# Splitting the cross-attention weights piece by piece within the first cross batch

### Which function is being tuned?

```python
x = _layernorm(x + _L0_attn_ref(x, ...))                        # 16 heads of 32
x = _layernorm(x + _L0_xattn_ref(x, ctx_1024, ctx_1024, Wq, Wk, Wv, Wo))
x = _layernorm(x + _L0_ffn_ref(x, Wr, W1, b1, W2, b2))          # top 2 of 8

def _L0_xattn_ref(query, key, value, Wq, Wk, Wv, Wo):           # 16 heads of 64
    q, k, v = heads(query @ Wq), heads(key @ Wk), heads(value @ Wv)
    scores = q @ k.T / sqrt(64), with -inf where |i - j| > 128
    return merge(softmax(scores) @ v) @ Wo
```

### Which lines change?

The block that split the weights is gone. Its memsets and masks move to the start of GpSimd's work in the cross block. The splitting becomes 32 steps `("w", ...)`, each a high half on ScalarE and a low half on VectorE for 512 columns: 8 among the steps that prepare batch 0, 24 within batch 0. Batch 0 comes out of the loop, and TensorE waits for each piece before it uses it. The identity and the inputs' tile `xs` are now allocated outside both attentions; the identity is the one of self attention, and the first inputs are loaded ahead with three of the weights. The low halves lie over the raw weights, and Wo is loaded whole.

```diff
-        with ExitStack() as sctx:
-            raw_o = sctx.enter_context(nc.sbuf_tensor("c_raw_o", [P, PAIRS // 2, D], F32))
...
-            @block.gpsimd
-            def _(pool):
...
-                i, tiles, where = pieces[1]
-                pool.wait_ge(w_in[1], 16)
-                pool.wait_ge(w_hi, 2)
-                pool.tensor_tensor(wl[i][:, tiles, :], where, fp(wh[i][:, tiles, :]), ALU.subtract)
-
-            @block.vector
-            def _(dve):
-                for n in (0, 2, 3, 4):
...
-            @block.scalar
-            def _(act):
-                for n, (i, tiles, where) in enumerate(pieces):
-                    act.wait_ge(w_in[n], 16)
-                    act.activation(wh[i][:, tiles, :], where, ACT.Copy, scale=D2 ** -0.5 if n == 0 else 1.0).then_inc(w_hi, 1)
...
+def piece(name, *at):
+    return ("w", name) + at
+
+
+def with_pieces(order, after):
+
+    return [st for step in order for st in [step] + after.get(step, [])]
+
+
+V_PIECES = [[piece(2, c, k) for k in range(KT)] for c in range(2)]
+FIRST_PIECES = {("nx", 3): V_PIECES[0], ("nprj", 0): [piece(0, 1), piece(1, 1)]}
+BODY_PIECES = {("prj", m): [piece(0, m + 1), piece(1, m + 1)] for m in range(1, PAIRS - 1)}
+BODY_PIECES |= {("T", m, 0): [piece(3, m - 1)] if m else V_PIECES[1] for m in range(PAIRS)}
+BODY_PIECES |= {("nprj", 0): [piece(3, PAIRS - 1)]}
+FIRST_ACT2, FIRST_DVE2 = [[piece(0, 0), piece(1, 0)] + with_pieces(st, FIRST_PIECES) for st in (FIRST_ACT2, FIRST_DVE2)]
+ACT2_0, DVE2_0 = [with_pieces(st, BODY_PIECES) for st in (ACT2, DVE2)]
+SPLITS = [st for st in FIRST_ACT2 + ACT2_0 if st[0] == "w"]
...
+        def at_piece(tiles, step):
+
+            i = step[1]
+            if i < 2:
+                return tiles[i][:, :, step[2] * P:(step[2] + 1) * P]
+            return tiles[2][:, step[3], step[2] * 512:(step[2] + 1) * 512] if i == 2 else tiles[3][:, step[2], :]
...
+            sp.dma_start(raw[3][:, :, :], weights[3].rearrange("(t p) n -> p t n", p=P)).then_inc(w_in[3], 16)
...
+                    if kind == "w":
+                        act.wait_ge(w_in[i], 16)
+                        act.activation(at_piece(wh, step), at_piece(raw, step), ACT.Copy, scale=D2 ** -0.5 if i == 0 else 1.0).then_inc(s["w_hi"], 1)
...
             body(-1, FIRST_ACT2)
-            with act.Fori(0, B - 1) as b:
+            body(0, ACT2_0)
+            with act.Fori(1, B - 1) as b:
                 body(b, ACT2)
...
+            dve.wait_ge(s["made"], 2)
...
+                    if kind == "w":
+                        dve.wait_ge(s["w_hi"], SPLITS.index(step) + 1)
+                        low, whole, high = at_piece(wl, step), at_piece(raw, step), fp(at_piece(wh, step))
+                        if i == 0:
+                            dve.scalar_tensor_tensor(low, whole, D2 ** -0.5, high, ALU.mult, ALU.subtract).then_inc(s["w_lo"], 1)
+                        else:
+                            dve.tensor_tensor(low, whole, high, ALU.subtract).then_inc(s["w_lo"], 1)
...
+                split = {("nprj", 0): piece(1, 0), ("nv", 0): V_PIECES[0][-1]} if first else {}
+                if isinstance(b, int) and b == 0:
+                    split = {("prj", m): piece(1, m) for m in range(1, PAIRS)} | {("y", m): piece(3, m) for m in range(PAIRS)}
+                    split |= {("v", 1): V_PIECES[1][-1]}
                 for step in order:
                     kind, i = step[:2]
+                    if step in split:
+                        pe.wait_ge(s["w_lo"], SPLITS.index(split[step]) + 1)
...
+        ahead = [(xs[:, 0, :, :], x1[1].rearrange("(t p) d -> p t d", p=P), xs_in),
+                 (xs[:, 1, :, :], a["ctx_1024"][0].rearrange("(t p) d -> p t d", p=P), xs_in)]
+        ahead += [(raw[i][:, :, :], cross_weights[i].rearrange("(t p) n -> p t n", p=P), w_in[i]) for i in range(3)]
```

More of the change, by code:

```diff
@@ L187, with self_attention @@
 assert USES_BODY % RBANKS == 0
-def self_attention(nc, x, gamma, beta, weights, biases, rope, x1, ahead):
+def self_attention(nc, x, gamma, beta, weights, biases, rope, x1, ident, ahead):
     with ExitStack() as ctx:
@@ L208, in self_attention @@
         bias = [sb(f"a_bias{i}", [P, D]) for i in range(4)]
-        ident = sb("a_ident", [P, P])
         identb = sb("a_identb", [P, P], BF16)
@@ L787 @@
 assert USES_BODY2 % RBANKS2 == 0
+def piece(name, *at):
[10 more added lines that the diff above has]
+SPLITS = [st for st in FIRST_ACT2 + ACT2_0 if st[0] == "w"]
+assert SPLITS == [st for st in FIRST_DVE2 + DVE2_0 if st[0] == "w"] and len(SPLITS) == len(set(SPLITS)) == 4 * PAIRS
 class Ring2:
@@ L815, in freed, with cross_attention @@
         return self.use(step) + SLOTS2[step[0]] - 1 + RBANKS2
-def cross_attention(nc, x1, context, weights, x2, x2T, pooled_out, raw, w_in):
+def cross_attention(nc, x1, context, weights, x2, x2T, pooled_out, ident, xs, raw, w_in, xs_in):
     with ExitStack() as ctx:
@@ L831, in banks @@
             return [ctx.enter_context(nc.psum_tensor(f"{name}{i}", [P, 512], F32)) for i in range(n)]
-        xs = sb("c_xs", [P, 2, T, D])
+        wl = [sb(f"c_wl{i}", [P, KT, EMBED], F32R) for i in range(3)]
+        with nc.sbuf_tensor("c_raw3", [P, PAIRS, D], F32) as wo:
+            raw = raw + [wo]
+        wl += [sb("c_wl3", [P, PAIRS, D], F32R)]
         inTh = sb("c_inTh", [P, 2, KT, L], F32R)
@@ L841, in cross_attention @@
         probs = [sb(f"c_probs{j}", [P, T, L]) for j in range(2)]
[L844 to L848, removed]
+        wh = [sb(f"c_wh{i}", [P, KT, EMBED], F32R) for i in range(3)] + [sb("c_wh3", [P, PAIRS, D], F32R)]
         identb = sb("c_identb", [P, P], BF16)
@@ L862, in cross_attention @@
         S_ps, R_ps, Y_ps = banks("c_S", 2), banks("c_R", RBANKS2), banks("c_Y", 2)
-        names = ["xs_in", "acc_in", "out_done", "outT_done", "pooled_done", "s_ready", "max_ready", "exp_done", "norm_ready",
+        names = ["acc_in", "out_done", "outT_done", "pooled_done", "s_ready", "max_ready", "exp_done", "norm_ready",
                  "r_ready", "r_dve", "p_hi", "qk_hi", "x_hi", "v_hi", "xt_hi", "low_ready", "o_hi", "o_lo",
-                 "y_ready", "y_dve", "stat", "rstd_ready", "out_ready", "own_dve", "own_pool", "stood"]
+                 "y_ready", "y_dve", "made", "w_hi", "w_lo", "stat", "rstd_ready", "out_ready", "own_dve", "own_pool", "stood"]
         s = {n: sem("c_" + n) for n in names}
+        s["xs_in"] = xs_in
         def rows_of(tensor, b):
@@ L1000, in _ @@
         def _(pool):
+            for m in (identb[:, :], far[:, 0, :], far[:, 1, :]):
+                last = pool.memset(m, 0.0)
+            last.then_inc(s["made"], 1)
+            pool.memset(half[:, :], -0.5)
+            pool.memset(minus[:, :], -1.0)
+            for m in (acc[:, :, :], mv[:, :, :], rstd[:, :]):
+                pool.memset(m, 0.0)
+            pool.wait_ge(s["made"], 1)
+            for m in (identb,):
+                pool.affine_select(m[:, :], m[:, :], [[-1, P]], ALU.not_equal, 1.0, base=0, channel_multiplier=1)
+            pool.affine_select(far[:, 0, :], far[:, 0, :], [[-1, P]], ALU.is_ge, MASKED, base=0, channel_multiplier=1)
+            pool.affine_select(far[:, 1, :], far[:, 1, :], [[1, P]], ALU.is_ge, MASKED, base=0, channel_multiplier=-1).then_inc(s["made"], 1)
             pool.sem_inc(s["rstd_ready"], 1)
@@ L1153, in _ @@
             body(-1, FIRST_DVE2, OwnSteps())
-            with dve.Fori(0, B - 1) as b:
+            body(0, DVE2_0, OwnSteps())
+            with dve.Fori(1, B - 1) as b:
                 body(b, DVE2, OwnSteps(b))
@@ L1241, in _ @@
             body(-1, FIRST_PE2, True)
-            with pe.Fori(0, B - 1) as b:
+            body(0, PE2, False)
+            with pe.Fori(1, B - 1) as b:
                 body(b, PE2, False)
@@ L1758, in decoder_layer @@
     pooled = nc.dram_tensor("pooled", (P, KT, B + 1), F32).ap()
-    with nc.sbuf_tensor("c_raw", [P, 3, KT * EMBED], F32) as raw:
-        pass
     with ExitStack() as ctx:
-        w_in = [ctx.enter_context(nc.semaphore(f"c_w_in{i}")) for i in range(5)]
+        ident = ctx.enter_context(nc.sbuf_tensor("ident", [P, P], F32))
+        xs = ctx.enter_context(nc.sbuf_tensor("c_xs", [P, 2, T, D], F32))
+        with nc.sbuf_tensor("c_raw0", [P, KT, EMBED], F32) as wq, nc.sbuf_tensor("c_raw1", [P, KT, EMBED], F32) as wk, \
+                nc.sbuf_tensor("c_raw2", [P, KT, EMBED], F32) as wv:
+            raw = [wq, wk, wv]
+        w_in = [ctx.enter_context(nc.semaphore(f"c_w_in{i}")) for i in range(4)]
+        xs_in = ctx.enter_context(nc.semaphore("c_xs_in"))
         cross_weights = [a["L0_xattn_W" + c] for c in "qkvo"]
-        ahead = [(raw[:, i, :].rearrange("p (t n) -> p t n", t=KT), cross_weights[i].rearrange("(t p) n -> p t n", p=P), w_in[i])
-                 for i in range(3)]
+        ahead = [(xs[:, 0, :, :], x1[1].rearrange("(t p) d -> p t d", p=P), xs_in),
+                 (xs[:, 1, :, :], a["ctx_1024"][0].rearrange("(t p) d -> p t d", p=P), xs_in)]
```

(5 more changed lines are left out.)

### What does the profiler show before the change?

How to read it: one execution, slowest core, us unless ns; L and a number is a source line. 1 busy time by engine, 2 the same in 40 slices (tenths; PEclk the granted TensorE clock), 3 DMA queues, 4 the chain that set the end, 5 groups by cost and what they waited for, 6 DMA issues and landing times. The chain is left out here.

```text
span 3626.1 us, 70543 instructions
## 1 busy us (share of the span) xinstructions
PE 3439.2 (95%) x24247; PEld 3051.9 (84%) x24247; DVE 1780.4 (49%) x3006; ACT 1560.1 (43%) x3695; POOL 1246.0 (34%) x1751
## 2 busy tenths in 40 slices
PE   6999999995999999999999959999999999999998
PEld 5888888884888888888888859989998988988987
DVE  5676666765555555555555542332224343334241
ACT  2444444443555555555555542332224343334331
POOL 3545555552344444444444411121112121111111
PEclk8999999996999999999999979999999999999999
DMA  2010000003100110010100031321113332224221
GB/s 83 24 35 29 23 35 35 35 29 126 38 35 31 38 40 29 35 40 29 40 29 35 30 127 53 110 86 52 52 52 139 109 139 93 102 90 144 98 98 44
DMA packets 97818, 225.77 MB, mean 62 GB/s; under 512 B 7792, under 2 KB 8048, under 8 KB 97776
## 3 DMA queue, kind: packets, MB, share of 16 engines
q1 hardware_dynamic: 83952, 174.89, 13.5%
q0 software_dynamic: 13824, 50.34, 3.9%
HBM read 165.40 MB, written 59.80 MB: 62 GB/s over the span
## 5 line engine op out<-in xcount | busy, mean ns | idle before, releaser
L48 PE MATMUL e_H<-e_xh,e_w1h 128*128 128x256 f32 x2048 | 582.7, 285 | 25.4 <-DVE e_xl L1662 13.0
L1574 ACT ACTIVATE e_hf<-e_H,e_b1cur 128x256 f32<-128x256 f32 x512 | 214.5, 471 | 907.1 <-PE e_H L50 906.5
L50 PE MATMUL e_H<-e_xh,e_w1l 128*128 128x256 f32 x2048 | 582.4, 284 | 0.0
L49 PE MATMUL e_H<-e_xl,e_w1h 128*128 128x256 f32 x2048 | 582.3, 284 | 0.0
L1637 DVE TENSOR_TENSOR e_hl<-e_hf,e_hh 128x512 fp32r<-128x512 f32 x256 | 165.8, 689 | 838.3 <-ACT e_hh L1580 838.3
L48 PEld LDWEIGHTS e_H<-e_xh,e_w1h 128*128 128x128 f32 x2048 | 395.7, 193 | 33.3 <-issue 15.9
L48 PE MATMUL e_Y<-e_w2h,e_hh 128*128 128x512 f32 x1024 | 401.0, 392 | 2.9 <-DVE e_hl L1637 2.4
L49 PE MATMUL e_Y<-e_w2l,e_hh 128*128 128x512 f32 x1024 | 400.5, 391 | 0.0
L49 PEld LDWEIGHTS e_H<-e_xl,e_w1h 128*128 128x128 f32 x2048 | 395.7, 193 | 4.7
L50 PE MATMUL e_Y<-e_w2h,e_hl 128*128 128x512 f32 x1024 | 398.8, 389 | 0.0
L50 PEld LDWEIGHTS e_H<-e_xh,e_w1l 128*128 128x128 f32 x2048 | 395.6, 193 | 0.0
(11 more groups left out here) (219 smaller groups left out, 8544.3 us busy)
## 6 DMA issues: line engine op xcount, KB each, us to landing
e_raw<-in_L_ffn_W_dram SPq DMA_DIRECT2D x64, 1024.0 KB, 7.3
e_xraw<-x2T SPq DMA_DIRECT2D x32, 512.0 KB, 3.2
e_acc<-x POOLq DMA_DIRECT2D x32, 512.0 KB, 4.2
x<-e_acc POOLq DMA_DIRECT2D x32, 512.0 KB, 3.1
out_dram<-e_res POOLq DMA_DIRECT2D x32, 512.0 KB, 3.2
a_xs<-in_x_dram SPq DMA_DIRECT2D x17, 512.0 KB, 3.2
x<-c_acc SPq DMA_DIRECT2D x17, 512.0 KB, 2.8
x2T<-c_outT SPq DMA_DIRECT2D x17, 512.0 KB, 2.9
```

The source lines that it names most:

```text
L48: pe.matmul(out, sh, mh, start=first, stop=False)
L49: pe.matmul(out, sh, ml, start=False, stop=False)
L50: return pe.matmul(out, sl, mh, start=False, stop=last)
L1574: last = act.activation(hf[j][:, a, :], H_ps[2 * (c % 2) + j][:, a * L:(a + 1) * L], ACT.Gelu, bias=b1cur[:, FT * c + 2 * j + a:FT * c + 2 ...
```

### How fast was the old version?

| What | Before |
|---|---|
| Median of 3 runs | 3625.39 us (3622.73 to 3627.3) |
| The profiled execution's own time | 3627.64 us |
| Its span in the profile | 3626.1 us |
| TensorE (PE) busy | 3439.2 us, 95% |
| VectorE (DVE) busy | 1780.4 us, 49% |
| ScalarE (ACT) busy | 1560.1 us, 43% |
| GpSimd (POOL) busy | 1246.0 us, 34% |
| Granted TensorE clock, mean | 0.979 |

### What did the forecast say?

The prediction took TensorE to bound both stages. From 3625.4 us it took 24.6 for the earlier first projection and added 2 for new waiting in batch 0, giving 3603 us, range 3599 to 3609 us.

### Did it help?

Run time stayed within half a per cent, down by 0.48%.

| | Before | After |
|---|---|---|
| Median | 3625.39 us (3620.61 to 3627.3, 5 runs) | 3606.18 us (3605.72 to 3609.14, 5 runs) |
| Ratio after to before | | 0.9952, 95% interval 0.9939 to 0.9965 |
| Span of the profiled execution | 3626.1 us | 3604.4 us |
| TensorE, VectorE, ScalarE, GpSimd busy, us | 3439.2, 1780.4, 1560.1, 1246.0 | 3437.0, 1779.2, 1563.7, 1241.2 |

The kernel is 19.2 us faster. The busy times hardly changed: the same work is done, at another place.

The account below looks back on a forecast made before the run.

Parts of the forecast that it names:

- main term: Change of stage from self to cross attention: TensorE's first projection near 881.2 us against 905.79, 24.6 us earlier.
- what is given back: Batch 0 of cross attention: pieces stand ahead of maxima and exponentials, 0.1 to 0.4 us on each of eight pairs, about 2 us.
- TensorE bounds both sides: Self and cross attention: TensorE busy 68 of every 70 us in cross attention, so nearly every microsecond gained reaches the end.
- the masks' end and six operations of VectorE: Start of the cross stage: masks ready near 876.7 us, six 512-column operations of 0.69 us each, projection near 881.2 us.
- A load that fits on average: Batch 0: 24 pieces at about 0.60 us on ScalarE, 0.69 on VectorE, fit beside 40 and 39 busy of 70 us.
- the strongest way to the other side: Batch 0: VectorE and GpSimd slow each other, over 3 us lost on each of eight pairs, about 3626 us; given little chance.
- second term: New waiting in batch 0, added back against the gain: about 2 us over eight pairs.

### Why was the prediction right in the main term and short in what is given back?

The main cause of the outcome is that most of the weight splitting no longer stands ahead of TensorE's work. From the start of the stage to the first projection it took 31.4 us before and 6.1 us after, 25.2 us less. Since TensorE is busy for about 68 of 70 us in the batches behind, that shift reached the end, less what batch 0, the first of the 16 sequences, gave back: 3625.39 became 3606.18 us. With all 32 pieces ahead of the inputs, in the new block, the kernel took 3621.67 us, and the first projection came 24.2 us behind the stage's start. So about 7 us of the 25 came from the better form of the stage, whose parts no run took apart, and 18 from the overlap.

Point by point:

- The prediction said that TensorE bounds both sides and a shift of its first work carries to the end. This held: from the end of batch 0 to the last addition onto the output of cross attention it took 1119.6 us before and 1120.3 after, and from there to the end, the experts, 1515.6 and 1515.7.
- It said that the first projection comes 24.6 us earlier, from the masks' end and six operations of VectorE. Measured from the start of the stage it was 25.2 us. Right: the masks were ready 2.3 us behind the stage's start, as forecast, the six operations took 3.69 us in place of the forecast's six times 0.69, and the projection came 0.14 us behind them, where the forecast leaves 0.4 us without a reason.
- It gave no term to taking batch 0 out of the loop. The kernel before with only that changed took 3623.68 us against 3625.0, and its batch 0 (first projection to first addition onto the output) 85.3 us against 85.1. Right, to 0.2 us.
- It said that batch 0 gives back "0.1 to 0.4 us of new waiting on each of eight pairs, about 2 us". This is the step that failed, as a size. The stretch from the first exponential to the end of batch 0 grew by 3.9 us, from 77.3 to 81.2. With all pieces ahead of the stage's inputs and none in batch 0 it took 77.5 us, so the pieces are what cost it. A load that fits on average (39 + 17 us of 70) says little, as the pairs differ: the pair with four pieces of Wv ahead of its maxima grew by 1.86 us, four pairs with three pieces each by 0.4 to 0.6, and a pair with one by 0.1. The same waiting for each of eight pairs was the wrong form of the term.
- It named VectorE and GpSimd slowing each other as the strongest way to the other side, at over 3 us for each pair. The mechanism was there: GpSimd took up to 4.2 us in place of 3.64 from the reciprocal of a pair's sums to the end of its normalisation. With the same VectorE operations but one SBUF input each, GpSimd returned to 3.65 us and batch 0 won back 1.3 us. It was worth 1.3 us for the batch, not 3 us for a pair, and it slowed GpSimd, while each piece on VectorE mostly kept its 0.6 us.
- It left out the clock. After the change the first projection started at a granted clock of 0.50, TensorE's lower level of 1.2 GHz, and from there to the first exponential it took 9.2 us in place of 7.9. All of that lies in its first 24 products: they took 4.26 us in place of 2.95, one every 0.21 us until the granted clock rose and every 0.12 us from then on. Before the change the clock had risen during the transposes. With all pieces first, where TensorE had waited 20.2 us between transposes and projection, these products took 5.26 us and the stretch 10.2 us. Keeping TensorE busy with 28 extra products up to the stage didn't help: it still waited 4.02 us for VectorE behind the transposes, the clock fell there, and the products took 4.27 us and the stretch 9.2 us again. That the clock is the reason rests on the spacing of the products, which changes where the granted clock does; no run kept the clock up through the projection.

Together: 25.2 - 1.3 - 3.9 is 20.0 us, against 22.6 as forecast and 19.2 by the medians; the rest of the kernel was 0.7 us longer in the profile after. The gain was more than large enough to absorb a second term that was more than twice the forecast.

Of the 2.6 us that are not GpSimd's slowing, 1.5 lie in the pair with the four pieces of Wv and 0.8 in pairs 3 and 4. There two limits end within 0.1 us of each other: GpSimd's normalisation, and an addition on VectorE that frees a PSUM bank for TensorE. The addition is late because the two pieces of Wq and Wk stand ahead of it on VectorE and, on ScalarE, ahead of the copy that it reads. With the pieces' subtractions moved into a pause of VectorE, it was still late, for VectorE waited 1.14 us for ScalarE; with one input each, the subtractions left GpSimd alone, but the addition stayed late. Both times the steps from one pair's scores to the next stayed at 8.17 us against 7.77 before the change. With these pieces behind the addition on both engines, the step of pair 3, whose normalisation they happened to miss, was 7.76 us; that of pair 4, whose normalisation they hit, was 9.46 us. What stays open is the remaining 0.3 us, of which 0.2 come with batch 0 taken out of the loop, and why the pair behind the one with the four pieces of Wv got longer by 0.4 us when these were moved away.

### What carries over to other kernels?

Work that stands alone between two stages can be worth most of its length when it is spread over the idle time of engines that don't bound the next stage (here 20 of 25 us); take what it gives back from the chain between two pieces of the bounding engine's work, pair by pair, and not from the average load. Where GpSimd stands in that chain, keep VectorE operations that read two SBUF operands away from it, and check where a move puts them: moving the pieces of Wq and Wk a few steps back made batch 0 1.8 us longer. After removing one of two limits that end together, expect nothing until the other is gone as well, and look on every engine that has a part in it: a piece here had one on ScalarE and one on VectorE.

### What did the runs show of the hardware?

- VectorE's subtraction of 128x512 elements from two SBUF tensors slowed both kinds of GpSimd operation that started while it ran: two normalisations of 128x256 elements took up to 1.92 us in place of 0.94, and the reciprocal of only 128x2 elements, started at 915.77 us behind a subtraction of 915.65 us, 1.12 in place of 0.70. A reciprocal that started first (918.47 us, the subtraction at 918.86 us) kept its 0.71 us. A reduction of the same size with one SBUF input, at the places of the subtractions, left the normalisations at 0.93 us; no run put it ahead of a reciprocal.
- In the old stage, a VectorE subtraction that started at 885.16 us, while GpSimd's ran from 881.70 to 891.28 us, ended at 895.56 us. Behind GpSimd's end that leaves 4.28 us, near what 4096 elements take alone (two times 2.28 us): it hardly moved while GpSimd ran. The Trainium skill (SBUF — State Buffer, SBUF: two separate sides) describes the shared pair of ports as an exclusive lock that is held for the whole instruction; the trace agrees with these numbers.
- In the kernel before, the granted clock rose to 1.00 at 904.0 us, when TensorE, idle for 34.44 us before, had done nothing but transposes since 900.75 us. In the changed kernel the same transposes (3.65 us) were followed by 2.31 us of idle time, and the clock rose only at 881.1 us, 3.0 us into the projection.
- The price of the lower clock: a product of 256 columns came every 0.21 us at a granted clock of 0.50 and every 0.12 us at 1.00.
